# Another order of stored pairs, copies and one weight load in an attention block with 64 experts

## The diff under test

The order of the stored pairs between the late ones moves: pairs 7 to 10 are each taken one step earlier, pair 2 one step later. ScalarE copies pair 0's high part before the routing weights' rows, which now come after the next pair's SiLU. VectorE makes pair 0's low part ahead of pair 9's gate, and the low parts of stored and late products alternate by one rule. The last weight group's transfer stands behind the spread load of pair 27 in place of 28. GpSimd takes group 7's low part before pair 12's weighting, and group 15's behind pair 28's in place of 27's. Nothing is computed otherwise.

```diff
--- before.py
+++ after.py
@@ -38,13 +38,13 @@
 HALVED = 3
 SPREADS = 5
 ALL_PAIRS = 32
-LOADS_BEHIND = (16, 18, 22, 28)
-REST_BEHIND = (15, 16, 18, 19, 21, 22, 24, 27)
-
-ORDER = (0, 1, 2, 3, 4, 12, 5, 13, 14, 15, 6, 16, 17, 18, 7, 19, 20, 21, 8, 22, 23, 24, 9, 25, 26, 27, 28, 10, 29, 11, 30, 31, 32)
-STORED_PRODUCTS = {9: (1, 2), 11: (3,), 12: (4,), 13: (5,), 16: (6,), 19: (7,), 22: (8,), 25: (9,), 29: (10,), 30: (11,)}
-STORED_DOWNS = {11: (1,), 12: (2,), 13: (3,), 14: (4,), 16: (5,), 18: (6,), 21: (7,), 24: (8,), 27: (9,)}
-SPREADS_BEHIND = {11: (3,), 12: (4,), 13: (5,), 16: (6,), 18: (7,), 21: (8,), 24: (9,), 27: (10,), 30: (11,)}
+
+ORDER = (0, 1, 2, 3, 4, 12, 5, 13, 14, 15, 6, 16, 17, 7, 18, 19, 20, 8, 21, 22, 23, 9, 24, 25, 26, 27, 10, 28, 29, 11, 30, 31, 32)
+STORED_PRODUCTS = {9: (1,), 10: (2,), 11: (3,), 12: (4,), 13: (5,), 16: (6,), 18: (7,), 21: (8,), 24: (9,), 28: (10,), 30: (11,)}
+STORED_DOWNS = {10: (0,), 11: (1,), 12: (2,), 13: (3,), 14: (4,), 16: (5,), 18: (6,), 20: (7,), 23: (8,), 26: (9,)}
+SPREADS_BEHIND = {9: (1,), 10: (2,), 11: (3,), 12: (4,), 13: (5,), 16: (6,), 18: (7,), 20: (8,), 23: (9,), 26: (10,), 30: (11,)}
+LOADS_BEHIND = (16, 18, 22, 27)
+REST_BEHIND = (16, 18, 19, 21, 22, 24, 28)
 
 
 def rank(q):
@@ -74,10 +74,10 @@
 
 def downs_behind(n):
 
-    if n == 10:
-        return (0,)
+    if n == ALL_PAIRS - 1:
+        return (10,)
     if n == ALL_PAIRS:
-        return ORDER[rank(10):]
+        return ORDER[rank(10) + 1:]
     late_one = (n - 3,) if late(n - 3) else ()
     of = STORED_DOWNS.get(n, ())
     return tuple(sorted(late_one + of, key=rank))
@@ -676,13 +676,10 @@
                     gate_up(q, between=turn_weights if q == WEIGHTS_AT + 1 else None)
                 if q == WEIGHTS_AT + 1:
                     residual_sum()
-                    spread(1)
-                    spread(2)
-                elif q > WEIGHTS_AT + 1:
-                    for d in downs_behind(q):
-                        last_down() if d == LAST else down(d)
-                    for d in SPREADS_BEHIND.get(q, ()):
-                        spread(d)
+                for d in downs_behind(q):
+                    last_down() if d == LAST else down(d)
+                for d in SPREADS_BEHIND.get(q, ()):
+                    spread(d)
 
             for h in range(2):
                 pe.wait_ge(sem["yT_sb"], h + 1)
@@ -810,9 +807,10 @@
                 if q == WEIGHTS_AT:
                     act.wait_ge(sem["wT_ps"], 1)
                     copy(wT[:, :], ps[:, WT_BANK, :]).then_inc(sem["wT_sb"], 1)
+                    split_hidden(0)
+                if q == WEIGHTS_AT + 1:
                     act.wait_ge(sem["rows_ps"], 1)
                     copy(w_rows[:, :], ps[0:E, ROWS_BANK, :]).then_inc(sem["rows_sb"], 1)
-                    split_hidden(0)
                 for g in range(SPLIT, NG):
                     if split_after(g) == q:
                         split_group(g)
@@ -900,13 +898,15 @@
             rest_of_group(6)
             gate(4)
             gate(5)
+            rest_of_group(7)
             weigh(12)
+            weigh(13)
             gate(6)
-            weigh(13)
-            rest_of_group(7)
+            rest_of_group(8)
+            weigh(15)
             gate(7)
-            g = 8
-            for q in range(15, PAIRS + 1):
+            g = 9
+            for q in range(16, PAIRS + 1):
                 if weighted_on_pool(q):
                     weigh(q)
                 if q in REST_BEHIND:
@@ -1179,21 +1179,20 @@
 
             ve.wait_ge(sem["shared_silu_sb"], 1)
             v.tensor_tensor(hidden_of(0), silu_of(0), hidden_of(0), ALU.mult).then_inc(sem["hid_sb"], 1)
-            due = 0
-            for n in range(KEPT + 1, PAIRS):
+            gate(8)
+            rest_of_hidden(0)
+            due = None
+            for n in range(9, PAIRS):
                 if not weighted_on_pool(n):
                     gate(n)
-                if n == 10:
-                    rest_of_hidden(due)
-                for q in products_behind(n):
-                    if n == 9 or q != products_behind(n)[0]:
-                        hidden(q)
+                for k, q in enumerate(products_behind(n)):
+                    if k == 0 and due is not None:
                         rest_of_hidden(due)
-                    else:
-                        if n != 11:
-                            rest_of_hidden(due)
-                        hidden(q)
+                    hidden(q)
+                    if k:
+                        rest_of_hidden(due)
                     due = q
+
             last_gate(0)
             rest_of_hidden(due)
             last_gate(1)
@@ -1250,7 +1249,7 @@
 
 def split_after(g):
 
-    return 2 * g - AHEAD
+    return 11 if g == 7 else 2 * g - AHEAD
 
 
 # ---- launch: eight cores; the host only lays the data out ----
```

## What the kernel has to compute

```python
# x: (4, 1024, 128); softmax attention with biases, residual, layer norm, then
def ffn(x):                                   # 64 experts, hidden size 64, 8 of 64 per token
    scores = sigmoid(x @ gate_w.T)            # biased, best 4 of 8 groups, best 8 experts
    w_dense = weights of the chosen 8, divided by their sum, times 2.5   # zero elsewhere
    y = sum over e of w_dense[:, e:e+1] * ((silu(x @ We_gate[e]) * (x @ We_up[e])) @ We_down[e])
    return y + (silu(x @ Ws_gate) * (x @ Ws_up)) @ Ws_down
x = layernorm(x + attention(x))
x = layernorm(x + ffn(x))
```

## Baseline

| what | value |
|---|---|
| time, median of 3 | 123.46 us (123.19 to 124.44) |
| the profiled execution | 122.13 us, span 120.3 us on its slowest core |
| busy in the span | PE 87%, DVE 71%, ACT 62%, POOL 53% |
| TensorE waits for a hidden tile's low part | 48.9 to 51.2 us and 94.5 to 96.6 us |
| ScalarE copy of the routing weights' rows | at 46.29 us |
| last weight group | issued 89.17 us, landed 94.47 us |

### Its profile

How to read it: one execution, slowest core, us unless ns; L and a number is a source line. 1 busy time by engine, 2 the same in 40 slices (tenths; PEclk the granted TensorE clock), 3 DMA queues, 4 the chain that set the end, 5 groups by cost and what they waited for, 6 DMA issues and landing times.

```text
span 120.3 us, 1705 instructions; the slowest of 8 cores (119.2 to 120.3 us)
## 1 busy us (share of the span) xinstructions
PE 104.7 (87%) x514; PEld 83.6 (70%) x514; DVE 85.4 (71%) x227; ACT 75.1 (62%) x138; POOL 63.3 (53%) x49
## 2 busy tenths in 40 slices
PE   6989979987699989399999999999999389989920
PEld 1767879975578858177867888888888278758710
DVE  1586698748998893684498696686966177887752
ACT  4464999815299947830795776648853534656552
POOL 0046980379910009960898969969692076133000
PEclk9999999999999999977999999999999958999995
DMA  3999999300000000159556533954528503200002
GB/s 80 175 270 279 330 326 334 151 3 3 0 0 0 0 0 19 30 170 187 134 188 133 184 97 112 195 116 148 129 55 210 129 5 97 77 0 0 3 0 87
DMA packets 6617, 13.42 MB, mean 111 GB/s; under 512 B 1040, under 2 KB 1424, under 8 KB 6608
## 3 DMA queue, kind: packets, MB, share of 16 engines
q1 hardware_dynamic: 6608, 13.31, 41.1%
HBM read 12.91 MB, written 0.39 MB: 111 GB/s over the span
## 4 chain that ended last, share of the span: by engine, by line
DVE 22%; POOL 20%; DMA 17%; PE 15%; issue 12%; ACT 8%; SPq 3%; DVEq 0%; POOLq 0%; ACTq 0%
DMA w_raw<-w_pairs 12%; POOL act_g L894 9%; POOL w_lo L848 8%; PE ps L254 3%; DMA w_spread<-w_scratch 3%; PE ps L255 3%; PE ps L256 3%; ACT hid_hi L696 3%; DMA w_scratch<-w_rows 2%; DVE hid_lo L1165 2%; PE ps L505 2%; ACT gated L730 2%; POOL gated L889 2%; PE ps L495 2%; DVE hi L1044 1%
## 5 line engine op out<-in xcount | busy, mean ns | idle before, releaser
L1165 DVE TENSOR_TENSOR hid_lo<-ps,hid_hi 128x512 fp32r<-128x512 f32 (+1 forms) x32 | 21.8, 689 | 14.1 <-ACT hid_hi L696 13.7
L894 POOL TENSOR_TENSOR act_g<-act_g,w_spread 128x512 f32<-128x512 f32 x14 | 18.1, 1295 | 19.7 <-ACT act_g L783 19.7
L256 PE MATMUL ps<-x1T_hi,w_lo 128*128 128x512 f32 (+1 forms) x70 | 27.0, 385 | 0.0
L696 ACT ACTIVATE hid_hi<-ps 128x512 fp32r<-128x512 f32 (+2 forms) x36 | 20.4, 584 | 9.3 <-DVE ps L1161 5.2
L783 ACT ACTIVATE act_g<-ps 128x512 f32<-128x512 f32 x24 | 14.3, 599 | 13.8 <-PE ps L256 13.6
L848 POOL TENSOR_TENSOR w_lo<-w_raw,shared_room 128x768 fp32r<-128x768 f32 x12 | 22.1, 1849 | 0.0
L254 PE MATMUL ps<-x1T_hi,shared_room 128*128 128x512 f32 (+1 forms) x50 | 20.3, 406 | 0.3 <-POOL w_lo L848 0.3
L255 PE MATMUL ps<-x1T_lo,shared_room 128*128 128x512 f32 (+1 forms) x50 | 20.0, 401 | 0.0
L256 PEld LDWEIGHTS ps<-x1T_hi,w_lo 128*128 128x128 f32 x70 | 13.6, 195 | 2.8
L889 POOL TENSOR_TENSOR gated<-gated 128x512 f32<-128x512 f32 x7 | 8.9, 1293 | 11.4 <-DVE w_tok L1100 11.4
L256 PE MATMUL ps<-hid_hi,w_lo 128*128 128x512 f32 (+1 forms) x33 | 13.3, 402 | 0.0
(11 more groups left out here) (188 smaller groups left out, 216.0 us busy)
## 6 DMA issues: line engine op xcount, KB each, us to landing
w_raw<-w_pairs SPq DMA_DIRECT2D x16, 384.0 KB, 10.1
w_spread<-w_scratch SPq DMA_DIRECT2D x42, 128.0 KB, 3.5
x_tok<-x SPq DMA_DIRECT2D x2, 256.0 KB, 4.4
then<-then_in SPq DMA_DIRECT2D x1, 384.0 KB, 6.5
out<-x_tok SPq DMA_DIRECT2D x2, 128.0 KB, 1.7
first<-first_in SPq DMA_DIRECT2D x1, 194.0 KB, 2.6
w_scratch<-w_rows SPq DMA_DIRECT2D x1, 128.0 KB, 2.9
```

Of the source, the lines that this page charges most:

```text
L256: return nc.tensor.matmul(to, lhs[1], rhs[0], start=False, stop=stop)
L696: return nc.scalar.activation(to, of, ACT.Copy, **more)
L894: nc.gpsimd.tensor_tensor(silu_of(q), silu_of(q), w_spread[:, spread_slot(q), :], ALU.mult).then_inc(sem["weighted_sb"], 1)
L1165: v.tensor_tensor(hid_lo[units(q), hid_slot(q), :], hidden_of(q), hid_hi[units(q), hid_slot(q), :].bitcast(F32), ALU.subtract).then_inc(se ...
```

## Timing with the edit

New time over old: 0.942, so faster.

The changed kernel takes 116.28 us (median of 4 runs, 115.69 to 116.75) against 123.59 us for the kernel before beside it: a ratio of 0.942, 95% interval 0.934 to 0.949.

What follows compares the result with a forecast made beforehand. From routing weights to last pair TensorE was taken as the limit; waits of 4.2 us, clock loss of 3.3 and a 0.6 us wait made 8.1 us: 123.5 - 8.1 + 0.9, about 116.2 us, range 114.6 to 118.8.

Steps and rivals of the forecast that it cites:

- The first wait: TensorE waits for pair 0's low part, behind pair 1's product on VectorE; should vanish; two waits together cost 4.2 us.
- The clock drops: Granted clock between 1.2 and 2.4 GHz behind each of TensorE's two waits, costing about 3.3 us more.
- The second wait: Last weight group issued late, ScalarE standing behind it; issue about 4 us sooner should end TensorE's wait and clock drop.
- The third term: TensorE's 0.6 us wait at the matmul spreading pair 11's weights; moving stored pair 10 one step forward should end it.
- The charge of 0.9 us: Row copy about 1.9 us later, pair 12's margin gone, VectorE and GpSimd perhaps 1.5 us short; 0.9 us charged.
- 124.9: Opposite case: later row copy idles TensorE over 2 us, last group still late, eating all 8 us; slower: chance 0.02.

## Looking back

### Why the prediction was right

The gain came from two waits of TensorE in a stretch where TensorE is otherwise the limit. One was 2.1 us at 49.1 to 51.2 us, the other 2.1 us at 94.5 to 96.6 us on the slowest core, and the clock fell behind them. After the change TensorE waits for nothing between 47 and 106 us, the granted clock is 1.00 throughout, and the stretch from the routing weights to the closing transposes falls from 70.2 to 62.1 us on the slowest cores. With the first wait alone put back the kernel took 118.75 us, with the second alone (the old order of pairs and the old place of the last load) 119.56, against 116.28 with neither and 123.59 with both.

- **The first wait goes, right.** It was said to come from VectorE's order: pair 0's low part stood behind pair 1's product, and that behind the gate of pair 9. VectorE's timeline before shows that gate (waiting for ScalarE), the product and then the low part, the line of 64 rows:

```profile
48.99 0.69 DVE L1147 TENSOR_TENSOR gated<-act_g,ps 128x512 f32<-128x512 f32 x1 [2.66 <-ACT act_g L783]
49.71 0.70 DVE L1153 TENSOR_TENSOR ps<-gated,ps 128x512 f32<-128x512 f32 x1
50.44 0.69 DVE L1165 TENSOR_TENSOR hid_lo<-ps,hid_hi 64x512 fp32r<-64x512 f32 x1
```

  After, the low part stands between pair 8's gate and pair 9's:

```profile
46.95 0.69 DVE L1147 TENSOR_TENSOR gated<-act_g,ps 128x512 f32<-128x512 f32 x1
48.24 0.69 DVE L1165 TENSOR_TENSOR hid_lo<-ps,hid_hi 64x512 fp32r<-64x512 f32 x1 [0.60 <-ACT hid_hi L693]
49.81 0.69 DVE L1147 TENSOR_TENSOR gated<-act_g,ps 128x512 f32<-128x512 f32 x1 [0.88 <-ACT act_g L780]
```

  It ends at 48.93, and TensorE takes it at 50.10 us with no wait. With VectorE's order alone put back and ScalarE's copies left as changed, a wait of 1.84 us returned on every core, so VectorE's order is enough to bring it back. Whether ScalarE's copy ahead of the row copy was needed as well was not tried.

- **The clock drops are a cost of their own, right.** They were put at 3.3 us for the slowest core, from the clock in the windows. With the first wait alone put back, the same wait of 1.84 us costs 1.9 us on three of the four cores where the clock stays (2.3 us on the fourth, whose clock had been lowered at 32 to 40 us) and 3.4 to 4.9 us on the four where it falls. On a chip that held all cores at 0.81 the same kernel waited 1.4 us, and the stretch was 70.8 us on the two cores where the clock stayed and 72.1 to 74.0 us on the six where it fell to 0.50. With the wait filled by seven repeated matmuls the clock fell on none of eight cores (four of them at 0.81), and the stretch grew by 1.9 us on the two that can be compared. The Trainium skill, "TensorE: Matmul & The Clock Gate", Part 1, says of this gate that "the default state is throttled, and activity releases the throttle". The runs agree in that the clock fell in this stretch only behind a wait, to matmuls every 0.43 us (1.2 GHz) from one every 0.23 us (2.4 GHz), though not behind every wait.

  The sum of 3.3 us is that of the slowest core: before, the drop behind the first wait is seen on seven cores and behind the second on four. Behind the second, part of the loss came back: pair 11's spread, which follows, waited 0.6 us on those four cores and 1.6 us on the others.

- **The second wait goes, right, by more than one way.** The forecast had the load go out 4 us sooner against the work. Counted from the end of the routing weights it was issued at 89.17 - 44.88 = 44.3 us before and at 82.94 - 46.18 = 36.8 us after, 7.5 us sooner, of which some 3.8 us are the first wait's and its clock. ScalarE's wait for it, from its timeline before and after, went from 2.9 to 0.7 us:

```profile
94.50 0.85 ACT L696 ACTIVATE shared_room<-w_raw 128x768 fp32r<-128x768 f32 x1 [2.88 <-DMA w_raw<-w_pairs]
...
89.46 0.85 ACT L693 ACTIVATE shared_room<-w_raw 128x768 fp32r<-128x768 f32 x1 [0.71 <-DMA w_raw<-w_pairs]
```

  The new order of pairs without the new place of the load leaves ScalarE 1.3 to 1.7 us to wait and the stretch 0.8 to 1.3 us longer; the new place without the new order ends TensorE's second wait but for 0.3 us on one core of four, and pair 11's spread waits 1.3 to 1.6 us.

- **The third term missed.** It was 0.6 us for the wait at pair 11's spread. That wait did go, but one of 0.6 us for the last pair's low part came in its place, so on the slowest core the term gained nothing.

- **The charge of 0.9 us missed.** It was set aside for the later row copy, which was to leave GpSimd and VectorE short of pair 12's weights. The copy did come later, 3.4 us behind the routing weights in place of 1.3 us, but GpSimd waited only this long for the weights (total us, times, longest):

```profile
POOL act_g L892 <- DMA w_spread<-w_scratch: 0.4, 1, 0.4
```

  One reason lies in the change itself: it puts group 7's low part ahead of pair 12's weighting, and that kept GpSimd busy until 56.2 us, 0.4 us before it could go on. TensorE waited for nothing there, so its reserve took up the rest.

- **The total.** The terms by the slowest core's rows, 4.2 + 3.3 + 0.6 us, come to 8.1 us, and that core's stretch fell by 8.1 us, the slowest core after against the slowest before; a wait of 0.3 us for a group's low part and a last 0.2 us of lowered clock (0.96 from 100 to 104 us) went too and make up for most of the new 0.6. That 116.2 us was forecast and 116.28 measured is partly luck: the charge did not fall due, but the routing weights, ahead of the changed work, came 0.5 us later by the cores' medians. Two of the forecast's sums are off a little: 123.5 - 8.1 + 0.9 is 116.3, and with all 8.1 us lost it would be 124.4, not 124.9.

Put back one at a time, the two waits cost 2.5 and 3.3 us of the whole time, together 5.8 of the 7.3 us. Both together were not put back, but the kernel before has both, and its cores show the rest. Take the cores whose clock had not fallen ahead of the stretch. With the first wait and a drop behind it put back, three of the four have 65.4 us, 3.4 more than the changed kernel; with the second put back, where no drop followed, they have 64.8 us, 2.9 more. Together that makes 68.2 us. The kernel before has 68.7 and 69.0 us on the two such cores with a drop behind the first wait only; of the 0.5 to 0.8 us between, 0.3 is TensorE's wait for a weight group's low part, which neither of the two kernels had. That leaves at most 0.5 us to all other edits. The three cores with a drop behind both waits have 70.0 to 70.3 us, 1.0 to 1.5 us more.

### What to carry to other kernels

Where one engine is the limit, price its few remaining waits by the rows, and add what the granted clock loses behind each; a wait of 2 us cost up to 4.9 us here. Then look for the in-order neighbour that stands ahead of the awaited work without need: a product ahead of a low part on VectorE, or a copy on ScalarE that waits for a late load. Before moving a load, look at both of its conditions, its place in the queue and the buffer it waits for, and look further down, since a wait that is taken away can come back at the next order dependence.

### What the runs showed that had not been expected

The same wait of 1.84 us in one and the same run was followed by a clock drop on four cores and by none on the other four, and where it came it cost 1.5 us on three cores and 3.1 us on one. Behind the second wait, 0.7 to 2.5 us long in the kernel with the old order of pairs, the old place of the last load and the first wait gone, no core showed a drop. In the kernel before it did so on four cores, behind waits of 2.0 to 2.4 us. So in these runs the length of the wait alone did not decide whether the clock fell; what does is left open. The time is that of the slowest of eight cores, so one core on which it falls is enough.

On one chip whole cores stood at a granted clock of 0.81 from about 16 us on, neither of the two levels, and the kernel before took 129.35 us there against 123.98 us on another. The Trainium skill, "TensorE: Matmul & The Clock Gate", Part 1, speaks of a peak-current limit that takes a whole die to 13/16 of the clock, which is 0.81. The runs agree in that figure but not in its reach: in three of them two cores of each die were held there and the other two ran at the full clock. On held cores the wait for pair 0's low part was 1.4 us in place of 1.84, and on six of eight the clock fell further behind it, to 0.50.
